# Reordering the last stage of a graph transformer layer: three batches of Newton steps, a Gelu half ahead of the token copy, and added products on TensorE

## The chip, the cores and the metric

One core of a Trainium2 chip runs the whole layer in one launch. The metric is the device time of one execution in microseconds (us). The kernel before takes 794.91 us, the median of three runs (792.89 to 796.22).

## What is computed

`x` holds 3125 nodes of 256 features; 50000 edges go from `src` to `dst`. The layer is

```python
xn = layernorm(x)
x  = x + graph_attention(xn, edges, edge_weight, W, a_src, a_dst) + linear_attention(xn, W_qkv, W_out, b_out)
z  = layernorm(x)                                # biased variance, eps 1e-5
w  = z @ wr + br                                 # one weight for each token
sel = indices of top_k(w, 1562)[:1561]           # ties go to the lower index
y  = (gelu(z[sel] @ w1 + b1) @ w2 + b2) * w[sel] # 256 -> 1024 -> 256, tanh Gelu
x  = x + (z + y where selected, z elsewhere)
```

## The kernel before, in words

Nodes lie in NB = 25 tiles of 128 (`t` counts tiles; a tile is called a token tile below). The first 594 us of the span project the nodes, gather and sum the edges in 49 groups, and work the linear attention in between; nothing of that is touched. The order on each engine is written out by hand, and the engines are tied by counting semaphores. Each engine runs its own program in order, so whatever stands behind a waiting instruction waits too.

The last stage, from `final_factors` on:

- **VectorE (DVE).** L1092 to L1098 make the denominators for all 25 tiles in four operations. `add_graph(base, n)` (L1106, L1110) divides the sums and adds them to `x`, then `statistics` (L805, L808) takes mean and variance. For a batch, ScalarE takes the square root (`deviation`, L651) and `invert` the reciprocal (L813). The batches are tile 0, tiles 1 to 4, and then `add_graph` four times and one root for tiles 5 to 24. `norm_tokens(t)` (L1116) writes the normalised tile, `weigh_tokens(t)` (L1123) its 128 weights. `take_output(t)` (L1130) takes the result of tile t out of PSUM; takes 0 to 4 stand between the norms, one each fourth tile.
- **TensorE (PE).** For each t: `up(t)` (L611, 32 products into 1024 hidden columns), `turn_tokens(t+1)` (L601, two transposes), `down(t-1)` (L624, 16 products). `down(t)` uses one of three PSUM buffers, so for t of 3 or more it waits for the take of t-3.
- **ScalarE (ACT).** `take_tokens` (L771) copies the turned tile; L786 is the Gelu of the hidden columns, two halves of four operations each. The order for t is: copy of t+1, first half, second half. The root for tiles 5 to 24 stands behind the Gelu of tile 3 and changes the function table there and back.
- **Ranks.** When all 25 tiles have their weights, PE turns them at the end of its iteration WT_AT = 7 (L638), ACT copies them, and SP writes them to memory and spreads them to all partitions (`wrow`). `rank_tokens(t)` counts on DVE, for each token of tile t, the weights that come before it (L1161 and L1164 over all 3125 together, L1165 for the ties in the tile, L1167 the sum, L1169 the weight or zero). The last loop of DVE is: take (or, for tiles 23 and 24, `write_output`, L1136) tile t, and from t = WT_AT + 1 on two ranks behind each.
- **GpSimd (POOL)** adds the normalised tile to `x` (L402), and, when tile t has its rank and its take, weights and adds it (L410, L412). For tiles 23 and 24 it makes only the base (L415, L417), and DVE's `write_output` adds the product to it. SP sends each tile out.

```python
for t in range(taken, NB):          # DVE, the last loop; taken is 5 before
    if t < DIRECT: take_output(t)   # DIRECT = 23
    else: write_output(t)
    if t == WT_AT + 1: dve.wait_ge(S["weights_spread"], 16)
    if t >= WT_AT + 1:
        for _ in range(min(2, NB - ranked)):
            rank_tokens(ranked); ranked += 1
```

Of the kernel before, what the change touches and what calls it, by code (L numbers as in the profile page):

```python
# [6 lines left out]
P = 128  # L7
F32 = mybir.dt.float32
BF16 = mybir.dt.bfloat16
I32 = mybir.dt.int32  # L10
U16 = mybir.dt.uint16
ALU = mybir.AluOpType
# [3 lines left out]
HEADS, OUT_F = 4, 64  # L16
MIX_HEADS, DIM_HEAD = 4, 32
NEG_SLOPE, LN_EPS, DEN_EPS = 0.2, 1e-5, 1e-10
# [5 lines left out]
BODY = 5  # L24
# [3 lines left out]
def gps_layer(nc, x_in, src_in, dst_in, ew_in, gw_in, gas_in, gad_in, wqkv_in, wout_in, bout_in,  # L28
# [20 lines left out]
    NB = -(-N // P)  # L49
    REST = N - (NB - 1) * P  # L50
    HF = HEADS * OUT_F
    ROW = HF + HEADS
# [30 lines left out]
    with ExitStack() as ctx:  # L83
        def sb(name, shape, dt=F32):
            return ctx.enter_context(nc.sbuf_tensor(name, shape, dt))
# [7 lines left out]
        acc = sb("acc", [P, NB, ROW])  # L93
# [81 lines left out]
        wrow = kT[:, :]  # L175
        junk = xnT[:, BODY:, :, :].rearrange("p b c n -> p (b c n)")
        wtT = sb("wtT", [NB, P])

# [2 lines left out]
        for name in ("constants_ready y_weighted gelu_table masks_ready k_padding_zero wqkv_loaded "  # L183
                     "block_iota_ready sp_go table_cast dst_masked gp_go dve_go act_go deviation_ready b_out_loaded "
                     "w_loaded late_weights_loaded a_loaded w_times_a w_a_ready stats_ready mean_var_ready "
                     "rstd_ready xn_ready xn_turned xnT_ready h_projected rows_staged attn_dst_taken "
                     "k_projected k_taken query_turned query_taken b_out_added dst_loaded table_steps tables_stored ranges_loaded "
                     "last_dst_loaded padding_loaded attn_dst_split kmax_steps k_exp ksum_steps pair_made "
                     "pair_taken context_summed context_taken c2_multiplied c2_taken m_multiplied m_taken mix_multiplied mix_added "
                     "edge_max parts_summed logit_sum logit_leaky logit_weighted max_turned running_max exp_ready messages_half messages_ready columns_last columns_block attn_dst_last "  # L190
                     "attn_dst_block onehot_half onehot_last onehot_block summed_last summed_block added_last added_block "
                     "added_first sums_split factor_last factor_block factor_first max_kept_first "
                     "max_kept_last max_kept_block final_factors denominator_steps x1_steps weight_ready "
                     "weights_turned weights_taken weights_stored weights_spread counted rank_steps xn2_added "
                     "xn2_ready output_based direct_out xn2_turned xn2T_ready hidden_ready gelu_ready y_ready y_taken out_staged "
                     "split_steps acc_zeroed iota_taken b1_turned b1_taken").split():
            S[name] = sem("s_" + name)
# [8 lines left out]

        exq = ps[:, 7, 256:256 + 4 * TILES].rearrange("p (k h) -> p k h", k=TILES)
        iotap = ps[:, 7, 384:512]
        FIRST_BATCHES = ((0, 1), (1, BODY - 1))
        WT_AT = 7  # L210
        DIRECT = NB - 2
        DLP = 10
        TABLES_AT, LISTS_AT = 9, (19,)
# [207 lines left out]
        def _(pe):  # L421
# [174 lines left out]
            def turn_tokens(t):  # L596
                pe.wait_ge(S["xn2_ready"], t + 1)
                if t >= 2:
                    pe.wait_ge(S["xn2T_ready"], t - 1)
                for kc in range(KC):  # L600
                    m = pe.transpose(ps[:, t % 2, kc * P:(kc + 1) * P], acc[:, t, kc * P:(kc + 1) * P], ident[:, :])  # L601
                m.then_inc(S["xn2_turned"], 1)
# [22 lines left out]
                m.then_inc(S["y_ready"], 1)  # L625

            pe.transpose(ps[:, 6, 0:FC], b1r[:, :], ident[0:FC, 0:FC]).then_inc(S["b1_turned"], 1)
            turn_tokens(0)
            for t in range(NB + 1):
                if t < NB:  # L630
# [11 lines left out]
        def _(act):  # L642
# [6 lines left out]
            def deviation(base, n, mvs):  # L649
                act.wait_ge(S["mean_var_ready"], mvs)  # L650
                act.activation(sd[:, base:base + n], mv[:, base:base + n, 1:2].rearrange("p a b -> p (a b)"), ACT.Sqrt, bias=eps[:, 0:1]).then_inc(S["deviation_ready"], 1)  # L651
# [115 lines left out]
            def take_tokens(t):  # L767
                act.wait_ge(S["xn2_turned"], t + 1)
                if t >= BODY:
                    act.wait_ge(S["hidden_ready"], 2 * (t - BODY + 1))  # L770
                act.activation(xnT[:, t % BODY, :, :], ps[:, t % 2, 0:D].rearrange("p (c n) -> p c n", c=KC), ACT.Copy).then_inc(S["xn2T_ready"], 1)  # L771

            for base, n in FIRST_BATCHES:
                deviation(base, n, NB + base + n)
                if base == 0:
                    take_tokens(0)
            act.activation(negR[:, 0:1], eps[:, 0:1], ACT.Gelu_apprx_tanh).then_inc(S["gelu_table"], 1)
            for t in range(NB):
                if t + 1 < NB:
                    take_tokens(t + 1)  # L780
                if t >= 2:
                    act.wait_ge(S["y_ready"], t - 1)
                for half in range(2):
                    act.wait_ge(S["hidden_ready"], 2 * t + 1 + half)
                    for c in range(half * FC // 2, (half + 1) * FC // 2):
                        m = act.activation(hT[:, t % 2, c, :], ps[:, 2 + half, (c % 4) * P:(c % 4 + 1) * P], ACT.Gelu_apprx_tanh, bias=b1[:, c:c + 1])  # L786
                    m.then_inc(S["gelu_ready"], 1)
                if t == BODY - 2:
                    deviation(BODY, NB - BODY, 2 * NB)
                if t == WT_AT:  # L790
                    act.wait_ge(S["weights_turned"], 1)
                    act.activation(wtT[:, :], ps[0:NB, 7, 0:P], ACT.Copy).then_inc(S["weights_taken"], 1)
# [3 lines left out]
        def _(dve):  # L796
# [13 lines left out]
            def invert(base, n, k):  # L810

                dve.wait_ge(S["deviation_ready"], k)
                dve.reciprocal(rstd[:, base:base + n], sd[:, base:base + n]).then_inc(S["rstd_ready"], 1)  # L813
                dve.wait_ge(S["rstd_ready"], k)
# [273 lines left out]


            dve.wait_ge(S["final_factors"], 1)  # L1090
            fb = Fin[:, :].unsqueeze(2).to_broadcast([P, NB, HEADS])
            dve.tensor_tensor(rden[:, 0, :, :], acc[:, 0:NB, HF:ROW], fb, ALU.mult).then_inc(S["denominator_steps"], 1)  # L1092
            dve.wait_ge(S["denominator_steps"], 1)
            dve.tensor_scalar(rden[:, 1, :, :], rden[:, 0, :, :], DEN_EPS, None, ALU.add).then_inc(S["denominator_steps"], 1)
            dve.wait_ge(S["denominator_steps"], 2)
            dve.reciprocal(rden[:, 0, :, :], rden[:, 1, :, :]).then_inc(S["denominator_steps"], 1)
            dve.wait_ge(S["denominator_steps"], 3)
            dve.tensor_tensor(rden[:, 1, :, :], rden[:, 0, :, :], fb, ALU.mult).then_inc(S["denominator_steps"], 1)  # L1098
            dve.wait_ge(S["denominator_steps"], 4)

            def add_graph(base, n):

                for j in range(n):
                    t = base + j
                    r = rden[:, 1, t, :].unsqueeze(2).to_broadcast([P, HEADS, OUT_F])
                    dve.tensor_tensor(gsc[:, j, :].rearrange("p (h o) -> p h o", h=HEADS), acc[:, t, 0:HF].rearrange("p (h o) -> p h o", h=HEADS), r, ALU.mult).then_inc(S["x1_steps"], 1)  # L1106
                dve.wait_ge(S["x1_steps"], 2 * base + n)
                for j in range(n):
                    t = base + j
                    dve.tensor_tensor(x[:, t, :], x[:, t, :], gsc[:, j, :], ALU.add).then_inc(S["x1_steps"], 1)  # L1110
                dve.wait_ge(S["x1_steps"], 2 * (base + n))
                statistics(base, n, NB + base)

            def norm_tokens(t):

                dve.tensor_scalar(acc[:, t, 0:D], x[:, t, :], mv[:, t, 0:1], rstd[:, t:t + 1], ALU.subtract, ALU.mult).then_inc(S["xn2_ready"], 1)  # L1116
# [18 lines left out]
                dve.wait_ge(S["output_based"], t - DIRECT + 1)  # L1135
                dve.scalar_tensor_tensor(out=ob[:, t % 4, :], in0=ps[:, 4 + t % 3, 0:D], scalar=mw[:, t:t + 1], in1=x[:, t, :], op0=ALU.mult, op1=ALU.add).then_inc(S["direct_out"], 1)  # L1136

            for k, (base, n) in enumerate(FIRST_BATCHES):
                add_graph(base, n)
                invert(base, n, len(NORMED) + 1 + k)  # L1140
                for t in range(base, base + n):
                    norm_tokens(t)
            for i in range(1, NB // BODY):
                add_graph(i * BODY, BODY)
            invert(BODY, NB - BODY, len(NORMED) + 1 + len(FIRST_BATCHES))
            for t in range(BODY, NB):
                norm_tokens(t)
                weigh_tokens(t - BODY)
                if t % 4 == 3:
                    take_output(t // 4 - 1)  # L1150
            for t in range(NB - BODY, NB):
                weigh_tokens(t)
            taken = NB // 4 - 1


            def rank_tokens(t):
# [47 lines left out]
```

## Time and profile before

| | before |
|---|---|
| median of three runs | 794.91 us |
| the profiled execution, its time | 797.97 us |
| its span | 796.2 us |
| busy in the span: PE, DVE, POOL, ACT | 634.0, 526.6, 453.1, 184.8 us |
| granted TensorE clock, mean | 0.854 |

The span is what the profile covers of that execution; 1.8 us of its time lie around it. The profiled execution is 0.4% above the median of the three runs, so differences are worked out within it and then put onto the median. In all rows times are counted from the start of the span, and L numbers are lines of the kernel before.

### The profile page before, as it was taken

What the parts mean: (1) busy time and instruction counts of PE and PEld (TensorE: products, weight loads), DVE (VectorE), ACT (ScalarE), POOL (GpSimd) and SP (SyncE); (2) the same over time, 40 slices, a digit from 0 to 9 for tenths busy, and PEclk for the clock granted to TensorE, in tenths of its full rate; (3) what the DMA queues carried; (4) which work ended last, traced back from release to release, by engine and by line L of the source; (5) the groups of instructions that cost most, each with busy time, mean ns of one, the idle gap of its engine ahead of it and who ended that gap; (6) DMA issues with size and microseconds to landing.
All of it is one profiled execution on the core that took longest, in us unless ns stands there. A gap on an engine that the chain in (4) does not pass through costs nothing.

```text
span 796.2 us, 12778 instructions
## 1 busy us (share of the span) xinstructions
PE 634.0 (80%) x3279; PEld 516.3 (65%) x3280; DVE 526.6 (66%) x1295; ACT 184.8 (23%) x651; POOL 453.1 (57%) x511
## 2 busy tenths in 40 slices
PE   3885777677787677889788789786658999999995
PEld 2652565565676566557566566655547899999994
DVE  8714565565556575565756675656649991999994
ACT  2533111111111211111112112202223523332331
POOL 4217777777677777667767677676702260343314
PEclk9997678888868988787969788868868999999998
DMA  7258455545455555445545445553400002001000
GB/s 224 85 126 248 124 135 135 136 135 135 123 135 133 134 135 134 103 116 135 132 111 138 115 124 134 120 132 102 108 1 1 1 2 84 28 27 34 30 19 29
DMA packets 61659, 81.61 MB, mean 103 GB/s; under 512 B 30893, under 2 KB 42299, under 8 KB 61469
## 3 DMA queue, kind: packets, MB, share of 16 engines
q0 software_dynamic: 18816, 52.21, 24.6%
q1 hardware_dynamic: 41597, 27.41, 12.7%
q10 hardware_dynamic: 1184, 1.18, 0.5%
q8 instruction: 37, 0.61, 0.3%
q14 instruction: 25, 0.20, 0.1%
HBM read 74.11 MB, written 6.64 MB: 101 GB/s over the span
## 4 chain that ended last, share of the span: by engine, by line
DVE 26%; PE 23%; POOL 22%; issue 19%; DMA 4%; DVEq 2%; ACT 1%; ACTq 1%; POOLq 0%; SPq 0%
POOL G L392 22%; PE ps L500 9%; DVE xnT L1161 5%; DVE xnT L1164 5%; DMA G<-htab,srcr 4%; PE ps L624 3%; PE ps L611 2%; PE ps L572 2%; PE ps L435 2%; DVE msg L950 1%; DVE stats L805 1%; DVE G L1106 1%; DVE x L1110 1%; PE ps L448 1%; PE ps L570 1%
## 5 line engine op out<-in xcount | busy, mean ns | idle before, releaser
L392 POOL DMA_INDIRECT G<-htab,srcr x392 | 374.6, 956 | 154.2 <-issue 129.8
L500 PE MATMUL ps<-msg,oh 128*128 128x260 f32 x784 | 249.2, 487 | 70.2 <-DVE oh L964 70.2
L500 PEld LDWEIGHTS ps<-msg,oh 128*128 128x128 f32 x784 | 191.7, 251 | 122.2 <-issue 80.3
L950 DVE TENSOR_TENSOR msg<-G,ps 128x1024 f32<-128x1024 f32 x98 | 119.1, 1215 | 9.6 <-ACT ps L728 4.5
L611 PEld LDWEIGHTS ps<-xnT,w 128*128 128x128 f32 x800 | 95.1, 195 | 3.9 <-issue 1.8
L611 PE MATMUL ps<-xnT,w 128*128 128x128 f32 x800 | 95.6, 279 | 2.1 <-ACT wide L786 1.6
L624 PE MATMUL ps<-w,wide 128*128 128x256 f32 x400 | 90.7, 380 | 2.4 <-DVE acc L1130 2.4
L624 PEld LDWEIGHTS ps<-w,wide 128*128 128x128 f32 x400 | 74.0, 190 | 12.2 <-issue 3.2
L410 POOL TENSOR_SCALAR G<-acc,mw 128x256 f32<-128x256 f32 x23 | 21.2, 923 | 94.0 <-DVE mw L1169 34.4
L727 ACT ACTIVATE msg<-et,negR 128x32 f32<-128x32 f32 x49 | 15.7, 321 | 228.2 <-DVE rj L945 220.1
L964 DVE TENSOR_TENSOR oh<-ps,dmod 128x512 f32<-128x512 f32 x96 | 65.7, 684 | 0.0
L710 ACT ACTIVATE hst<-ps,mask 128x260 f32<-128x260 f32 x48 | 20.3, 473 | 161.6 <-PE ps L500 161.6
L933 DVE TENSOR_TENSOR et<-et,G 128x32 f32<-128x32 f32 x49 | 9.5, 194 | 69.6 <-DMA G<-htab,srcr 68.4
L786 ACT ACTIVATE wide<-ps,b 128x128 f32<-128x128 f32 x200 | 54.2, 389 | 3.5 <-PE ps L611 3.4
L476 PE MATMUL ps<-ad,ohT 128*128 x584 | 43.9, 206 | 13.5 <-DVE ohT L919 7.7
L402 POOL TENSOR_TENSOR x<-x,acc 128x256 f32<-128x256 f32 x25 | 22.0, 885 | 55.8 <-DVE acc L1116 55.8
L476 PEld LDWEIGHTS ps<-ad,ohT 128*128 128x128 bf16 x584 | 39.9, 167 | 17.7 <-issue 16.2
L1164 DVE TENSOR_SCALAR_CACHE_REDUCE xnT<-kT,wtok 128x3125 f32<-128x3125 f32 (+24 forms) x25 | 46.6, 1866 | 0.0
L1161 DVE TENSOR_SCALAR_CACHE_REDUCE xnT<-kT,wtok 128x128 f32<-128x128 f32 (+23 forms) x24 | 44.9, 1872 | 0.0
L919 DVE TENSOR_SCALAR ohT<-dstb,nodeid 128x1024 bf16<-128x1024 uint16 x49 | 24.2, 493 | 29.1 <-issue 27.6
L945 DVE TENSOR_SCALAR_CACHE_REDUCE rj<-ps,negR 128x128 f32<-128x128 f32 x48 | 16.6, 347 | 39.6 <-PE ps L496 38.4
L496 PE MATMUL ps<-ident,rm 128*128 128x128 f32 x98 | 20.8, 294 | 22.7 <-DVE rm L939 22.6
(154 smaller groups left out, 706.1 us busy)
## 6 DMA issues: line engine op xcount, KB each, us to landing
dstb<-dstu_d SPq DMA_DIRECT2D x49, 256.0 KB
G<-htab,srcr POOLq DMA_INDIRECT x392
htab<-hst SPq DMA_DIRECT2D x25, 130.0 KB, 2.3
out<-G SPq DMA_DIRECT2D x24, 128.0 KB, 1.7
w<-in_L_ffn_w SPq DMA_DIRECT2D x4, 512.0 KB
kT<-w_d SPq DMA_DIRECT2D x1, 1600.0 KB, 6.4
x<-in_x SPq DMA_DIRECT2D x2, 640.0 KB, 9.5
srcr<-in_src SPq DMA_DIRECT2D x48, 4.0 KB
```

Source lines behind the costliest of these rows:

```text
L392: gp.indirect_dma_start(G[:, q % RING, k, :], None, htab, bass.IndirectOffsetOnAxis(ap=srcr[:, q, k:k + 1], axis=0)).then_inc(s_g[q % RING ...
L402: gp.tensor_tensor(x[:, t, :], x[:, t, :], acc[:, t, 0:D], ALU.add).then_inc(S["xn2_added"], 1)
L476: m = pe.matmul(ps[:, p, WP * k:WP * (k + 1)], ohT[:, columns, k:GE:TILES], ad3[:, bass.ds(b, 1), :, :].rearrange("p a j h -> p (a j h)"), ...
L500: m = pe.matmul(ps[:, 3, 0:ROW], oh[:, k, :], msg[:, k, :], start=(k == 0), stop=(k == TILES - 1))
L611: m = pe.matmul(ps[:, 2 + half, (c % 4) * P:(c % 4 + 1) * P], w1[:, kc, c * P:(c + 1) * P], xnT[:, t % BODY, kc, :], start=(kc == 0), stop ...
L624: m = pe.matmul(ps[:, 4 + t % 3, 0:D], hT[:, t % 2, c, :], w2[:, c, :], start=(c == 0), stop=(c == FC - 1))
L786: m = act.activation(hT[:, t % 2, c, :], ps[:, 2 + half, (c % 4) * P:(c % 4 + 1) * P], ACT.Gelu_apprx_tanh, bias=b1[:, c:c + 1])
L919: dve.tensor_scalar(ohT[:, 0, :], dstb[:, q, :], nodeid[:, bass.ds(last, 1)], None, ALU.is_equal).then_inc(S["columns_last"], 1)
L950: dve.tensor_tensor(msg[:, tiles, 0:HF].rearrange("p k (h o) -> p k h o", h=HEADS), G[:, q % RING, tiles, 0:HF].rearrange("p k (h o) -> p ...
L964: return dve.tensor_tensor(oh[:, tiles, :], iotap.unsqueeze(1).to_broadcast([P, HALF, P]), d.unsqueeze(2).to_broadcast([P, HALF, P]), ALU. ...
L1161: dve.tensor_scalar(junk[:, 0:lo], wrow[:, 0:lo], wt, 0.0, ALU.is_ge, ALU.add, accum_out=cnt[:, t, 0:1]).then_inc(S["counted"], 1)
L1164: dve.tensor_scalar(junk[:, lo:N], wrow[:, lo:N], wt, 0.0, ALU.is_gt, ALU.add, accum_out=cnt[:, t, 1:2]).then_inc(S["counted"], 1)
```

## The change

DVE makes the denominators in two parts (tiles 0 to 4, then 5 to 24). ScalarE takes the roots of tiles 0 and 1 alone, each as a batch; the other tiles come in three batches (2 to 4, 5 to 9, 10 to 24) whose inverse roots DVE works out itself, from an integer guess and three Newton steps, twelve small operations for a batch. Takes 0 to 3 stand between the graph additions of the last two batches, takes 4 to 6 between the norms; weights are made two tiles behind the norms. ScalarE copies tile t+1 between the two Gelu halves of tile t. PE runs 24 products of the identity with itself ahead of the first turn. WT_AT goes from 7 to 9. Below, the hunks that only declare tiles and semaphores are left out.

```diff
 
         exq = ps[:, 7, 256:256 + 4 * TILES].rearrange("p (k h) -> p k h", k=TILES)
         iotap = ps[:, 7, 384:512]
-        FIRST_BATCHES = ((0, 1), (1, BODY - 1))
-        WT_AT = 7
+
+        ROOTED = ((0, 1), (1, 1))
+        STEPPED = ((2, BODY - 2), (BODY, BODY), (2 * BODY, NB - 2 * BODY))
+        GUESS, NEWTON = 0x5F3759DF, 3
+        WARM = 24
+        WT_AT = 9
         DIRECT = NB - 2
         DLP = 10
         TABLES_AT, LISTS_AT = 9, (19,)
...
                 m.then_inc(S["y_ready"], 1)
 
             pe.transpose(ps[:, 6, 0:FC], b1r[:, :], ident[0:FC, 0:FC]).then_inc(S["b1_turned"], 1)
+
+            for _ in range(WARM):
+                pe.matmul(ps[:, 5, 0:P], ident[:, :], ident[:, :], start=True, stop=True)
             turn_tokens(0)
             for t in range(NB + 1):
                 if t < NB:
...
                     act.wait_ge(S["hidden_ready"], 2 * (t - BODY + 1))
                 act.activation(xnT[:, t % BODY, :, :], ps[:, t % 2, 0:D].rearrange("p (c n) -> p c n", c=KC), ACT.Copy).then_inc(S["xn2T_ready"], 1)
 
-            for base, n in FIRST_BATCHES:
+            for base, n in ROOTED:
                 deviation(base, n, NB + base + n)
                 if base == 0:
                     take_tokens(0)
             act.activation(negR[:, 0:1], eps[:, 0:1], ACT.Gelu_apprx_tanh).then_inc(S["gelu_table"], 1)
             for t in range(NB):
-                if t + 1 < NB:
-                    take_tokens(t + 1)
                 if t >= 2:
                     act.wait_ge(S["y_ready"], t - 1)
                 for half in range(2):
...
                     for c in range(half * FC // 2, (half + 1) * FC // 2):
                         m = act.activation(hT[:, t % 2, c, :], ps[:, 2 + half, (c % 4) * P:(c % 4 + 1) * P], ACT.Gelu_apprx_tanh, bias=b1[:, c:c + 1])
                     m.then_inc(S["gelu_ready"], 1)
-                if t == BODY - 2:
-                    deviation(BODY, NB - BODY, 2 * NB)
+                    if half == 0 and t + 1 < NB:
+                        take_tokens(t + 1)
                 if t == WT_AT:
                     act.wait_ge(S["weights_turned"], 1)
                     act.activation(wtT[:, :], ps[0:NB, 7, 0:P], ACT.Copy).then_inc(S["weights_taken"], 1)
...
 
 
             dve.wait_ge(S["final_factors"], 1)
-            fb = Fin[:, :].unsqueeze(2).to_broadcast([P, NB, HEADS])
-            dve.tensor_tensor(rden[:, 0, :, :], acc[:, 0:NB, HF:ROW], fb, ALU.mult).then_inc(S["denominator_steps"], 1)
-            dve.wait_ge(S["denominator_steps"], 1)
-            dve.tensor_scalar(rden[:, 1, :, :], rden[:, 0, :, :], DEN_EPS, None, ALU.add).then_inc(S["denominator_steps"], 1)
-            dve.wait_ge(S["denominator_steps"], 2)
-            dve.reciprocal(rden[:, 0, :, :], rden[:, 1, :, :]).then_inc(S["denominator_steps"], 1)
-            dve.wait_ge(S["denominator_steps"], 3)
-            dve.tensor_tensor(rden[:, 1, :, :], rden[:, 0, :, :], fb, ALU.mult).then_inc(S["denominator_steps"], 1)
-            dve.wait_ge(S["denominator_steps"], 4)
+            def denominators(lo, n, done):
+                part_of = slice(lo, lo + n)
+                f = Fin[:, part_of].unsqueeze(2).to_broadcast([P, n, HEADS])
+                dve.tensor_tensor(rden[:, 0, part_of, :], acc[:, part_of, HF:ROW], f, ALU.mult).then_inc(S["denominator_steps"], 1)
+                dve.wait_ge(S["denominator_steps"], done + 1)
+                dve.tensor_scalar(rden[:, 1, part_of, :], rden[:, 0, part_of, :], DEN_EPS, None, ALU.add).then_inc(S["denominator_steps"], 1)
+                dve.wait_ge(S["denominator_steps"], done + 2)
+                dve.reciprocal(rden[:, 0, part_of, :], rden[:, 1, part_of, :]).then_inc(S["denominator_steps"], 1)
+                dve.wait_ge(S["denominator_steps"], done + 3)
+                dve.tensor_tensor(rden[:, 1, part_of, :], rden[:, 0, part_of, :], f, ALU.mult).then_inc(S["denominator_steps"], 1)
+                dve.wait_ge(S["denominator_steps"], done + 4)
 
             def add_graph(base, n):
...
                 dve.wait_ge(S["output_based"], t - DIRECT + 1)
                 dve.scalar_tensor_tensor(out=ob[:, t % 4, :], in0=ps[:, 4 + t % 3, 0:D], scalar=mw[:, t:t + 1], in1=x[:, t, :], op0=ALU.mult, op1=ALU.add).then_inc(S["direct_out"], 1)
 
-            for k, (base, n) in enumerate(FIRST_BATCHES):
+            def invert_by_steps(base, n, done):
+
+                s = slice(base, base + n)
+                dve.wait_ge(S["mean_var_ready"], NB + base + n)
+                dve.tensor_scalar(vr[:, s], mv[:, s, 1:2].rearrange("p a b -> p (a b)"), LN_EPS, None, ALU.add).then_inc(S["newton_steps"], 1)
+                dve.wait_ge(S["newton_steps"], done + 1)
+                dve.tensor_scalar(gi[:, s], vr[:, s].bitcast(I32), 1, None, ALU.arith_shift_right).then_inc(S["newton_steps"], 1)
+                dve.wait_ge(S["newton_steps"], done + 2)
+                dve.tensor_scalar(yr[:, 0, s].bitcast(I32), gi[:, s], -1.0, float(GUESS), ALU.mult, ALU.add).then_inc(S["newton_steps"], 1)
+                dve.wait_ge(S["newton_steps"], done + 3)
+                for k in range(NEWTON):
+                    last = k == NEWTON - 1
+                    dve.scalar_tensor_tensor(out=yr[:, 1, s], in0=yr[:, 0, s], scalar=-0.5, in1=yr[:, 0, s], op0=ALU.mult, op1=ALU.mult).then_inc(S["newton_steps"], 1)
+                    dve.wait_ge(S["newton_steps"], done + 4 + 3 * k)
+                    dve.tensor_tensor(yr[:, 1, s], yr[:, 1, s], vr[:, s], ALU.mult).then_inc(S["newton_steps"], 1)
+                    dve.wait_ge(S["newton_steps"], done + 5 + 3 * k)
+                    dve.scalar_tensor_tensor(out=rstd[:, s] if last else yr[:, 0, s], in0=yr[:, 1, s], scalar=1.5, in1=yr[:, 0, s], op0=ALU.add, op1=ALU.mult).then_inc(S["newton_steps"], 1)
+                    dve.wait_ge(S["newton_steps"], done + 6 + 3 * k)
+
+            denominators(0, BODY, 0)
+            for k, (base, n) in enumerate(ROOTED):
                 add_graph(base, n)
                 invert(base, n, len(NORMED) + 1 + k)
-                for t in range(base, base + n):
+                norm_tokens(base)
+            denominators(BODY, NB - BODY, 4)
+
+            taken = 0
+            for k, (base, n) in enumerate(STEPPED):
+                for lo in range(base, base + n, BODY):
+                    add_graph(lo, min(BODY, n))
+                    if lo >= 2 * BODY:
+                        for _ in range(2 if lo == 2 * BODY else 1):
+                            take_output(taken)
+                            taken += 1
+                invert_by_steps(base, n, k * (3 + 3 * NEWTON))
+                for t in range(base, min(base + n, 2 * BODY)):
                     norm_tokens(t)
-            for i in range(1, NB // BODY):
-                add_graph(i * BODY, BODY)
-            invert(BODY, NB - BODY, len(NORMED) + 1 + len(FIRST_BATCHES))
-            for t in range(BODY, NB):
-                norm_tokens(t)
-                weigh_tokens(t - BODY)
-                if t % 4 == 3:
-                    take_output(t // 4 - 1)
-            for t in range(NB - BODY, NB):
-                weigh_tokens(t)
-            taken = NB // 4 - 1
+                    weigh_tokens(t - 2)
+            for t in range(2 * BODY, NB + 2):
+                if t < NB:
+                    norm_tokens(t)
+                weigh_tokens(t - 2)
+                if t % 6 == 4:
+                    take_output(taken)
+                    taken += 1
 
 
             def rank_tokens(t):
```

## Rows read from the trace of the kernel before

**Rows 1.** The page, the chain that ended last, shares by engine.
```profile
DVE 26%; PE 23%; POOL 22%; issue 19%; DMA 4%; DVEq 2%; ACT 1%; ACTq 1%; POOLq 0%; SPq 0%
```

**Rows 2.** Windows, the rank phase: length, busy PE, PEld, DVE, ACT, POOL, PEclk, DMA.
```profile
675.00:784.00 109.00, 108.21 (x744) 101.50 (x742) 107.26 (x212) 36.52 (x134) 34.69 (x42) 1.00 0.08 26
```

**Rows 3.** Timeline, from the last take before the ranks: start, us, instruction, idle.
```profile
674.55 0.42 DVE L1130 TENSOR_TENSOR acc<-ps,b2b 128x256 f32<-128x256 f32 x1 [6.82 <-PE ps L624]
674.90 3.47 DVE L1164 TENSOR_SCALAR_CACHE_REDUCE xnT<-kT,wtok 128x3125 f32<-128x3125 f32 x1
...
678.68 0.16 DVE L1167 TENSOR_REDUCE rank<-cnt 128x1 f32<-128x3 f32 x1
678.88 0.16 DVE L1169 SCALAR_TENSOR_TENSOR mw<-rank,wtok 128x1 f32<-128x1 f32 x1
...
683.16 0.42 DVE L1130 TENSOR_TENSOR acc<-ps,b2b 128x256 f32<-128x256 f32 x1
691.89 0.42 DVE L1130 TENSOR_TENSOR acc<-ps,b2b 128x256 f32<-128x256 f32 x1
```

**Rows 4.** Groups by shape, two forms of L1161: busy us, mean ns, idle.
```profile
L1161 DVE TENSOR_SCALAR_CACHE_REDUCE xnT<-kT,wtok 128x3072 f32<-128x3072 f32 x1 | 3.4, 3403 | 0.0
L1161 DVE TENSOR_SCALAR_CACHE_REDUCE xnT<-kT,wtok 128x256 f32<-128x256 f32 x1 | 0.5, 472 | 0.0
```

**Rows 5.** Timeline, from the last rank to the end.
```profile
783.53 0.16 DVE L1169 SCALAR_TENSOR_TENSOR mw<-rank,wtok 128x1 f32<-128x1 f32 x1
784.27 0.92 POOL L410 TENSOR_SCALAR G<-acc,mw 128x256 f32<-128x256 f32 x1 [2.74 <-DVE acc L1130]
...
790.39 0.72 POOL L417 TENSOR_TENSOR x<-G,x 128x256 f32<-128x256 f32 x1
791.22 0.48 DVE L1136 SCALAR_TENSOR_TENSOR G<-ps,mw,x 128x256 f32<-128x256 f32 x1 [1.22 <-POOL x L417]
```

**Rows 6.** Timeline, around take 0 and down(3).
```profile
632.39 0.47 DVE L1123 CUSTOM_DVE_ANT_0 wprod<-acc,wrb,brb 128x256 f32<-128x256 f32 x1
...
633.52 0.47 DVE L1123 CUSTOM_DVE_ANT_0 wprod<-acc,wrb,brb 128x256 f32<-128x256 f32 x1
...
633.93 0.41 DVE L1130 TENSOR_TENSOR acc<-ps,b2b 128x256 f32<-128x256 f32 x1
...
634.49 3.69 PE L624 MATMUL ps<-w,wide 128*128 128x256 f32 x16 [1.44 <-DVE acc L1130]
```

**Rows 7.** The chain in order of time, PE in its steady run: start, us.
```profile
638.18 3.57 PE ps L611 x32
641.97 3.46 PE ps L624 x16
```

**Rows 8.** Timeline, the front of the stage.
```profile
591.57 0.23 PE L627 MATMUL ps<-ident,b1r 8*128 8x8 f32 x1
...
594.19 0.26 DVE L1092 TENSOR_TENSOR rden<-acc,Fin 128x100 f32<-128x100 f32 x1
...
594.73 0.78 DVE L1096 RECIPROCAL rden<-rden 128x100 f32<-128x100 f32 x1
...
597.76 0.16 DVE L813 RECIPROCAL rstd<-sd 128x1 f32<-128x1 f32 x1 [0.36 <-ACT sd L651]
597.96 0.41 DVE L1116 TENSOR_SCALAR acc<-x,mv,rstd 128x256 f32<-128x256 f32 x1
...
599.59 5.88 PE L611 MATMUL ps<-xnT,w 128*128 128x128 f32 x32 [0.47 <-ACT xnT L771]
```

**Rows 9.** The chain in order of time, DVE's graph additions.
```profile
598.38 1.88 DVE G L1106 x4
...
618.84 1.66 DVE G L1106 x5
...
624.53 1.66 DVE G L1106 x5
```

**Rows 10.** Windows, PE alone, the front: length, busy, PEclk, DMA.
```profile
594.00:604.00 10.00, 5.10 (x23) 0.50 0.01 2
```

More of the change, by code:

```diff
@@ L177, in gps_layer @@
         wtT = sb("wtT", [NB, P])
+        vr = sb("vr", [P, NB])
+        yr = sb("yr", [P, 2, NB])
+        gi = sb("gi", [P, NB], I32)
         S = {}
@@ L192, in gps_layer @@
                      "added_first sums_split factor_last factor_block factor_first max_kept_first "
-                     "max_kept_last max_kept_block final_factors denominator_steps x1_steps weight_ready "
+                     "max_kept_last max_kept_block final_factors denominator_steps newton_steps x1_steps weight_ready "
                      "weights_turned weights_taken weights_stored weights_spread counted rank_steps xn2_added "
```

## The prediction, made before the changed kernel ran

> **What bounds the kernel now.** I read the shares of the chain first: DVE 26%, PE 23%, POOL 22% [rows 1]. An average over 796 us doesn't say which of them the last 200 us hang on, so I cut the last stage into stretches. Two of them carry the argument.
>
> In the rank phase DVE and PE are both full: in a window of 109.0 us DVE is busy for 107.26 and PE for 108.21, at clock 1.00 [rows 2]. Who sets the pace is told by the distance of two takes. PE needs 3.57 us for an up and 3.46 for a down; with the turn between them (641.97 - 638.18 = 3.79) a token tile costs PE 3.79 + 3.46 = 7.25 us [rows 7]. DVE's takes stand 691.89 - 683.16 = 8.73 us apart [rows 3]: two ranks and a take. So DVE is slower than PE there and sets the end; PE only lives off results that lie ready. The phase begins at take 8, at 674.55, which had waited 6.82 us for PE's down(8); the first rank starts right behind it, at 674.90, without a gap, so the spread weights were there already and PE's result was what came last [rows 3]. It ends with the last rank's L1169 at 783.53 + 0.16 = 783.69 [rows 5]. Its length is 783.69 - 674.55 = 109.1 us: 13 takes of 0.42 and 25 ranks of (109.1 - 5.5) / 25 = 4.15 us.
>
> Behind it stands a tail. Takes 21 and 22 were still to be made, and POOL had four tiles to do: it starts at 784.27 and ends at 790.39 + 0.72 = 791.11, and the last write ends at 791.22 + 0.48 = 791.70 [rows 5]. The span ends 4.5 us later (796.2).
>
> At the front, take 0 stands on DVE behind all 25 graph additions, at 633.93, and down(3) waited for it: 1.44 us idle, start at 634.49 [rows 6]. From there PE runs without a gap to down(8). So the start of the ranks hangs on take 0, and before that DVE sets the end too.
>
> **The change, part by part.** The end is: (start of the take after which ranks begin) + 109.1 + tail.
>
> *Where take 0 comes (DVE from 594.19 on).* Small operations: a reciprocal of 100 columns costs 0.78, of one column 0.16 [rows 8]; by a straight line 0.28 for the 20 columns of five tiles and 0.66 for 80. The other three denominator operations are 0.26 for 100 columns; I take 0.18 and 0.24. With some 0.03 between them: 0.9 for tiles 0 to 4 and 1.45 for the rest. Before, one tile from 594.19 to its norm at 597.96 took 3.77, of which 1.65 are denominators, so addition, statistics, ScalarE's root and reciprocal take 2.1. Five tiles of additions and statistics take 624.53 - 618.84 = 5.7 [rows 9]; beside POOL's work the first product is slower (four in 1.88 where five take 1.66, so 0.55 more), for which I add 0.5 to a batch. A norm and a weight beside POOL come every 633.52 - 632.39 = 1.13 [rows 6]. A Newton step isn't in the trace. The nearest rows are L1167 and L1169, 0.16 each and 0.20 apart with a semaphore between them [rows 3]; between 0.16 and 0.29 (the 100-column operation with its gap), I take 0.20, so 12 x 0.20 = 2.4 for a batch (1.9 to 3.5).
> In order: denominators 0.9 and tile 0 2.1, 597.2; its norm 0.4 and tile 1 with POOL beside it 2.6, its norm 0.4, 600.6; denominators 1.45, 602.1; three additions 3.6, 605.7; steps, 608.1; three norms with weights 3.4, 611.5; five additions 6.2, 617.7; steps, 620.1; five norms 5.65, 625.8; five additions 6.2, 632.0; take 0, 632.4. Before, take 0 ended at 634.34 and down(3) started 0.15 later. Now down(3) starts at 632.5, 2.0 us earlier. That is all that the front gives: ten additions moved behind take 0 (11.4 us) pay for two Newton batches (4.8) and the two norms and five weights moved ahead of it, and little more.
>
> *Later takes.* Take 1 ends at 632.8, take 2 at 638.9, take 3 at 645, take 4 at 649, take 6 at 662; down(4) to down(9) want takes 1 to 6 at 639.8, 647.0, 654.3, 661.5, 668.8 and 676.0. No wait. The last weight is made at about 666 (645 + 2.4 of steps + 15 x 1.13 + two weights), and PE turns the weights behind down(8), at 672. No wait either.
>
> *WT_AT 7 to 9.* This is the part that decides. The ranks now begin behind take 10, not take 8, and take 10 needs down(10): two token tiles of 7.25 us later on PE. DVE, which is the slower engine from there on, idles for them. The take before the ranks starts at 674.55 - 2.0 + 14.5 = 687.0, 12.5 us later. The ranks are the same instructions, two to a take, 13 takes in both kernels: 109.1 us, end at 796.1. With WT_AT = 9 the last rank falls behind take 22, not 20, so takes 21 and 22 lie inside.
>
> *The tail.* POOL has only tile 24's base to make behind the last rank: 0.1 + 0.92 + 0.72 and two gaps make 1.9, then the write, 0.11 + 0.48, so 2.5 us in place of 791.70 - 783.69 = 8.0. It saves 5.5. The last DMA stays at 4.5.
>
> *Sum.* +12.5 - 5.5 = +7.0 us: span 803.2, and 794.91 + 7.0 = **801.9 us** on the median.
>
> *The rest costs nothing here.* 24 products of the shape of an up's take 24 x 3.57 / 32 = 2.7 us at the full clock, about 5.7 at the low one (up(0) took 5.88 for 32, most of it at 0.50 [rows 8, 10]); they start at 591.8 behind L627 and end by 597.5, before tile 0's norm. They could save up to 5.88 - 3.57 = 2.3 us of up(0). But turn(2) waits for norm 2 (608.5), and down(3) for take 0, so a faster up(0) only makes PE wait longer for DVE. The Gelu half ahead of the copy is of the same kind: it lets up(1) start earlier, into the same wait. The root for tiles 5 to 24 with its two table loads goes; PE's gap there was take 0's, so it hid nothing.
>
> *The skill against the trace.* L1161 takes 3403 ns for 3072 elements and 472 for 256: 2931 / 2816 = 1.04 ns an element [rows 4]. The Trainium skill (VectorE: DVE Perf Modes, "The perf-mode tier table") has a tensor-scalar operation on fp32 in SBUF at two elements a cycle, 1227 ns for 2048; by it a rank would cost little more than half, DVE would not be the bound, and the last rival below would be the forecast. The trace disagrees for this form, which also sums, so the sum goes by the row.
>
> **The rivals.**
> 1. *PE never waits for DVE at the front.* If DVE were some 3.6 us faster than my list, down(3) would go at PE's own pace: up(0) from 598.9, up(1) from 603.5, down(0) from 607.3, down(10) from 679.8, take 10 at 683.4. Then +8.9 - 5.5 = +3.4: 798.3 us, within 0.5%. For it: DVE's gaps in my list are estimates. Against: 3.6 of 38 us is more than their sum at the lower bounds (Newton 1.0, contention 1.5). It is also the floor: the added products and the Gelu order can't bring more.
> 2. *DVE is slower at the front*: Newton steps at their upper bound (2.2 us more before take 0) and all contention doubled (1.5). down(3) at 636, +10.7: 805.6 us.
> 3. *The other side: PE sets the end, not DVE.* If a rank cost under 3.7 us instead of 4.15, the phase would end before PE's down(24), at 632.5 + 20 x 7.25 + 2 x 3.5 = 784.5, and the end would be 784.6 + 0.6 + 4.5 = 789.7, 6.5 us earlier: 788.4 us. The point is 3.7 us a rank. For it: PE is as full as DVE in the window [rows 2]. Against: 8.73 between takes against 7.25, and the same rank instructions stand in both kernels.
> 4. *The change doesn't reach the stage it names*: the 594 us before it move by more than its effect, with nothing edited there. The three runs lie 3.3 us apart, so it is small.
>
> **How the numbers follow.** Forecast (+5.0 to +9.0, so 799.9 to 803.9) 0.66; rival 1, 0.10; rival 2, 0.14; rival 3, 0.04; rival 4, 0.06 (faster 0.01, same 0.03, slower 0.02). 0.5% is 4.0 us, about what a measurement of this kernel can tell from no change. Faster 0.05, same 0.13, slower 0.82. The range goes from rival 1's floor less 1 us, 797.3, to rival 2, 805.6.
>
> **What would show it.** Right: take 0 ends near 632.4 and down(3) starts behind it after an idle of 1 to 2 us; the first L1164 at about 687.4, straight behind take 10, which waited for down(10); takes 8.73 apart and 109 us to the last rank; one POOL base behind it; last write 2.5 us later. A clock of 1.00 in up(0) with no gain at down(3) would show that the added products only lengthen a wait. Wrong: a first rank before 683, a rank under 4 us, or PE's down(24) as the last to end.

## The result, and the profile after

The changed kernel is slower: 805.55 us (median of four runs, 798.47 to 810.31) against 793.90 (four runs of the kernel before, 791.26 to 796.22), a ratio of 1.0136 with a 95% interval of 1.0085 to 1.0187. The forecast was 801.9, and 797.3 to 805.6 as the range; the measured median lies 0.05 us inside its upper edge. Timed a second time (e5 below) the same kernel stands at 1.0102 (1.0061 to 1.0143). The ratios leave out three executions that ran over 1.5% longer than the fastest of their kernel: 1844 us (before), 2677 us (e3) and 796.87 us (e9).

The profiled execution took 808.24 us, with a span of 806.4. The last stage begins with the first denominator operation, so I count from there. The timeline of the changed kernel, from that operation to down(3) (start, us, instruction, idle before it):

```profile
597.23 0.18 DVE L1102 TENSOR_TENSOR rden<-acc,Fin 128x20 f32<-128x20 f32 x1
...
601.69 3.84 PE L618 MATMUL ps<-xnT,w 128*128 128x128 f32 x32 [0.47 <-ACT xnT L781]
...
609.15 0.17 DVE L1152 TENSOR_SCALAR vr<-mv 128x3 f32<-128x3 f32 x1
...
611.54 0.41 DVE L1126 TENSOR_SCALAR acc<-x,mv,rstd 128x256 f32<-128x256 f32 x1
...
612.01 0.44 PE L608 MATMUL ps<-ident,acc 128*128 128x128 f32 x2 [1.95 <-DVE acc L1126]
...
634.81 0.72 DVE L1140 TENSOR_TENSOR acc<-ps,b2b 128x256 f32<-128x256 f32 x2
635.35 3.69 PE L631 MATMUL ps<-w,wide 128*128 128x256 f32 x16 [1.17 <-DVE acc L1140]
```

The stage starts at 597.23, 3.04 us later than before's 594.19 [rows 8], and of the instructions ahead of it only the 24 products are new (PE starts them at 594.76, behind its last work there). A batch of Newton steps lasts 611.54 - 609.15 = 2.39 us. PE waits 1.95 us for norm 2 and 1.17 us for take 0 (the row at 634.81 holds takes 0 and 1 together), and down(3) starts 635.35 - 597.23 = 38.1 us into the stage; before it was 634.49 - 594.19 = 40.3 [rows 6]. This is the whole gain of the front, 2.2 us.

The same kernel where the ranks begin and where they end:

```profile
689.91 0.42 DVE L1140 TENSOR_TENSOR acc<-ps,b2b 128x256 f32<-128x256 f32 x1 [6.82 <-PE ps L631]
690.26 3.46 DVE L1203 TENSOR_SCALAR_CACHE_REDUCE xnT<-kT,wtok 128x3125 f32<-128x3125 f32 x1
...
698.51 0.42 DVE L1140 TENSOR_TENSOR acc<-ps,b2b 128x256 f32<-128x256 f32 x1
...
799.24 0.16 DVE L1208 SCALAR_TENSOR_TENSOR mw<-rank,wtok 128x1 f32<-128x1 f32 x1
799.33 0.48 DVE L1146 SCALAR_TENSOR_TENSOR G<-ps,mw,x 128x256 f32<-128x256 f32 x1
799.57 0.92 POOL L422 TENSOR_SCALAR G<-b2b,mw 128x256 f32<-128x256 f32 x1 [0.63 <-issue]
800.57 0.72 POOL L424 TENSOR_TENSOR x<-G,x 128x256 f32<-128x256 f32 x1
801.40 0.48 DVE L1146 SCALAR_TENSOR_TENSOR G<-ps,mw,x 128x256 f32<-128x256 f32 x1 [1.59 <-POOL x L424]
```

The first row is take 10, which has again waited 6.82 us for PE as take 8 did [rows 3], but 92.7 us into the stage instead of 80.4: 12.3 us later. To the end of the last rank it is 799.40 - 689.91 = 109.5 us (109.1 before). Behind it POOL makes one base, and the last write ends at 801.88, 2.5 us later instead of 8.0 [rows 5]: 5.5 us saved. Together +12.3 + 0.4 - 5.5 = +7.2: the stage is 806.4 - 597.23 = 209.2 us long, and 796.2 - 594.19 = 202.0 before.

### The profile page after: what moved, and what is told of

It reads as the page before. It is cut to its first block, busy times and chain, and to the rows that moved or that the text cites. A ratio compares the mean times of both kernels' runs of the same rounds, so it can differ in the third digit from the quotient of the medians.

```text
span 806.4 us, 12910 instructions
## 1 busy us (share of the span) xinstructions
PE 636.1 (79%) x3327; PEld 518.4 (64%) x3328; DVE 533.1 (66%) x1334; ACT 185.0 (23%) x648; POOL 453.4 (56%) x511
## 4 chain that ended last, share of the span: by engine, by line
PE 28%; DVE 26%; issue 17%; POOL 16%; DMA 8%; DVEq 3%; ACT 1%; ACTq 1%; SPq 0%; POOLq 0%
POOL G L399 15%; PE ps L507 13%; DMA G<-htab,srcr 6%; DVE xnT L1200 5%; DVE xnT L1203 5%; PE ps L631 3%; PE ps L618 3%; DVE msg L958 2%; PE ps L442 2%; PE ps L579 2%; DVEq L247 1%; DMA avec<-in_L_gnn_a_dst 1%; DVE oh L972 1%; PE ps L455 1%; PE ps L577 1%
## 5 line engine op out<-in xcount | busy, mean ns | idle before, releaser
L618 PEld LDWEIGHTS ps<-xnT,w 128*128 128x128 f32 x800 | 93.0, 192 | 2.7 <-ACT xnT L781 1.4
L618 PE MATMUL ps<-xnT,w 128*128 128x128 f32 x800 | 93.6, 275 | 0.9 <-ACT xnT L781 0.9
L794 ACT ACTIVATE wide<-ps,b 128x128 f32<-128x128 f32 x200 | 57.0, 371 | 90.1 <-PE ps L618 90.1
L953 DVE TENSOR_SCALAR_CACHE_REDUCE rj<-ps,negR 128x128 f32<-128x128 f32 x48 | 16.6, 346 | 39.8 <-PE ps L503 39.6
```

The lines of the kernel that those rows point to most:

```text
L618: m = pe.matmul(ps[:, 2 + half, (c % 4) * P:(c % 4 + 1) * P], w1[:, kc, c * P:(c + 1) * P], xnT[:, t % BODY, kc, :], start=(kc == 0), stop ...
```

## The experiments

The stage length of the profiled execution decides here: two executions of the changed kernel (the second is e5) both have 209.2 us. The ratios (five rounds, but three for e7 and e8) stand beside it, and in every row the interval holds the difference of the stages, taken over before's median. "Into the stage" is counted from the first denominator operation.

| kernel | first denominator | span | stage | take ahead of the ranks, into the stage | ratio to before (95%) |
|---|---|---|---|---|---|
| before | 594.19 | 796.2 | 202.0 | 80.4 | |
| changed | 597.23 | 806.4 | 209.2 | 92.7 | 1.0136 (1.0085, 1.0187) |
| e1 | 591.11 | 802.1 | 211.0 | 94.8 | 1.0127 (1.0101, 1.0153) |
| e2 | 591.08 | 796.8 | 205.7 | 85.8 | 1.0065 (1.0039, 1.0092) |
| e3 | 586.24 | 795.4 | 209.2 | 92.7 | 1.0097 (1.0069, 1.0125) |
| e4 | 590.23 | 788.0 | 197.8 | 73.1 | 0.9938 (0.9914, 0.9962) |
| e5 | 586.14 | 795.3 | 209.2 | 92.7 | 1.0102 (1.0061, 1.0143) |
| e6 | 587.65 | 784.5 | 196.9 | 72.6 | 0.9934 (0.9905, 0.9963) |
| e7 | 590.32 | 799.6 | 209.3 | 87.7 | 1.0093 (1.0060, 1.0125) |
| e8 | 589.15 | 798.3 | 209.2 | 92.7 | 1.0096 (1.0061, 1.0132) |
| e9 | 591.88 | 787.8 | 195.9 | 71.7 | 0.9915 (0.9890, 0.9939) |

**e1, WT_AT alone.**

```diff
-        WT_AT = 7
+        WT_AT = 9
```

> The kernel before with WT_AT at 9 in place of 7, nothing else. My theory: the point at which the ranks begin is what costs; they start behind take 10, two token tiles of 7.25 us later, and the tail gets 5.5 us shorter: last stage +9.0 us, so slower than before by about 9 us, with the first L1164 at about 495 us from the first denominator less 400 (95 us behind it, 80.7 before). Rival: the Newton batches and the moved takes cost the time and WT_AT only names a place; then this kernel stands within 2 us of before.

The kernel before, with this one number changed, has a stage of 211.0 us, 9.0 more. This part alone costs more than the whole change; with WT_AT at 9, the rest of the change gives 1.8 us back. In the other order the parts are worth something else (e7).

**e2 and e7, the changed kernel with WT_AT = 8 and 7.**

> The changed kernel with WT_AT at 8 in place of 9. My theory: ranks one token tile earlier (-7.25 us), one take and two more POOL tiles behind the last rank (+3.7 us): 3.5 us faster than the changed kernel, the last stage 205.7 us from the first denominator to the end of the span. PE waits under 0.5 us for the last weight. Rival: the weights come late and WT_AT = 9 was needed; then PE stalls behind down(7) for several us and the time is that of the changed kernel or worse.

205.7 us as expected, 3.5 less than the changed kernel. PE waits 0.20 us for the last weight behind down(7), so WT_AT = 9 wasn't needed for that.

> The changed kernel with WT_AT at 7 as before, so that what is left of the change is its front. My theory: the front makes the last weight about 8 us later after the first denominator than before, PE waits some 7.4 us for it behind down(6), and the ranks begin behind a take 8 at 85.9 us from the first denominator (80.4 before, 92.7 in the changed kernel): last stage 207.8 us, 5.8 us more than before. So moving WT_AT answers a delay that the front makes. Rival: the front alone is harmless and the stage is within 2 us of before.

Half met. PE's wait is there, as long as expected (timeline of e7, PE):

```profile
650.23 3.62 PE L631 MATMUL ps<-w,wide 128*128 128x256 f32 x16
661.27 0.41 PE L648 MATMUL ps<-ident,wtok 128*25 128x128 f32 x1 [7.42 <-DVE wtok L1133]
661.48 5.60 PE L618 MATMUL ps<-xnT,w 128*128 128x128 f32 x32
```

The stage is 209.3, not 207.8, because the wait of 7.42 us has a price behind it: up(8) takes 5.60 us in place of 3.73. The windows of e7 (length, busy PE, granted clock, DMA share, GB/s) show why:

```profile
653.00:656.00 3.00, 0.85 (x4) 1.00 0.00 0
656.00:659.00 3.00, 0.00 (x0) 0.92 0.00 0
659.00:662.00 3.00, 0.73 (x4) 0.50 0.00 0
662.00:664.00 2.00, 2.00 (x11) 0.50 0.03 6
664.00:666.00 2.00, 2.00 (x14) 0.66 0.86 301
```

The clock fell from 2.4 to 1.2 GHz (1.00 to 0.50) during the wait and came back only in the middle of up(8). I had left these 1.9 us out. The Trainium skill (TensorE: Matmul & The Clock Gate, "Part 1: The HAM clock gate") says that the throttled state is the default and activity releases it; the rows agree. So moving WT_AT does answer a delay that the front makes: the last weight is made 70.9 us into the stage, and 62.5 before (656.66 - 594.19).

This run also shows that the parts of the change don't add up. The front alone, with WT_AT left at 7, costs 209.3 - 202.0 = 7.3 us; going from there to 8 gives 3.6 back, and going on to 9 loses 3.5 again. WT_AT = 9 alone costs 9.0 (e1). Both together cost 7.2. PE turns the weights at a fixed place in its order and stands still there until the last one is made: with this front, 7 is too early a place, and 9 puts the ranks off for nothing.

**e3 and e8, the added products and the Gelu half, each taken out of the changed kernel.** e3 leaves the 24 products out; e8 is:

```diff
             for t in range(NB):
+                if t + 1 < NB:
+                    take_tokens(t + 1)
...
-                    if half == 0 and t + 1 < NB:
-                        take_tokens(t + 1)
```

> The changed kernel without the 24 products ahead of the first turn. My theory: up(0) takes 5.9 us in place of 3.8 at the low clock, PE's wait for norm 2 shrinks from 1.95 us to about 0, down(3) still waits for take 0: the last stage within 0.3 us of the changed kernel. Rival: the products pay; then the stage is 2 us longer.

> The changed kernel with ScalarE's order as before (copy of tile t+1, then both Gelu halves). My theory: up(1) starts about 1.1 us later, inside PE's wait for norm 2, and the last stage is within 0.3 us of the changed kernel's. Rival: the half ahead of the copy pays for every tile; then the stage is longer by several us.

Both stages are 209.2 us, as the changed kernel's. In e3 up(0) is slow, PE doesn't wait for norm 2, and it waits less for take 0 (timeline of e3, PE):

```profile
590.94 6.43 PE L618 MATMUL ps<-xnT,w 128*128 128x128 f32 x32 [0.47 <-ACT xnT L779]
...
624.33 3.69 PE L631 MATMUL ps<-w,wide 128*128 128x256 f32 x16 [0.48 <-DVE acc L1138]
```

6.43 us against 3.84, and yet down(3) starts 624.33 - 586.24 = 38.1 us into the stage as in the changed kernel; only its idle before it is 0.48 and not 1.17. In e8 PE waits 0.85 us for norm 2 instead of 1.95, and down(3) again starts 627.26 - 589.15 = 38.1 us into the stage:

```profile
627.26 3.69 PE L631 MATMUL ps<-w,wide 128*128 128x256 f32 x16 [1.17 <-DVE acc L1140]
```

**e5, the changed kernel again.**

> The changed kernel itself once more, to separate what it does in the last stage from the 594 us ahead of it. Its last stage is 7.2 us longer than before's by the two traces; its median was 11.7 us higher. My theory: the other 4.5 us are chance of the part that was not edited, whose length differs from one execution to the next by several us in every kernel; so the ratio comes out near 1.009 (+7.2 us) and not near 1.0136. Rival: the new tiles and the semaphore shift something ahead of the stage for good; then it stays at +11 us or more.

The ratio came out at 1.0102, 8.1 us on before's 793.74. The two profiled executions of one and the same kernel begin the last stage at 597.23 and 586.14 us and have the same stage of 209.2. The 11 us between them lie ahead of the stage. Nor do the other profiled executions point to a lasting shift ahead of the stage: the column of the first denominator has a mean of 590.0 us over the six executions of the changed kernel and its variants, and 591.0 over the five of the kernel before and its variants. So the first median's excess is most likely chance. This isn't shown beyond doubt: the two intervals overlap, and a shift of a few us isn't excluded. What varies ahead of the stage was not looked into.

**e4, the ranks behind take 7.** The kernel before, with:

```diff
-                if t == WT_AT + 1:
+                if t == WT_AT:
                     dve.wait_ge(S["weights_spread"], 16)
-                if t >= WT_AT + 1:
+                if t >= WT_AT:
```

> The kernel before, with the ranks begun behind take 7 (wait for the spread weights there, two ranks from t = 7 on) in place of take 8; WT_AT stays 7. My theory: the spread weights lie ready some 6 us before take 8, so the first rank starts about 6.7 us earlier and the last ends at 776.9 on the scale of the trace of before; then PE's down(24) sets the end: 3.5 us faster than before. Rival: the wait before the first rank is the spread itself, and nothing is gained.

Faster: a stage of 197.8 us, 4.2 less where 3.5 were expected, and 0.9938. The first rank waits only 0.32 us for the weights (timeline of e4):

```profile
663.33 0.42 DVE L1130 TENSOR_TENSOR acc<-ps,b2b 128x256 f32<-128x256 f32 x1 [6.93 <-PE ps L624]
664.07 3.46 DVE L1164 TENSOR_SCALAR_CACHE_REDUCE xnT<-kT,wtok 128x3125 f32<-128x3125 f32 x1 [0.32 <-issue]
...
783.08 0.48 DVE L1136 SCALAR_TENSOR_TENSOR G<-ps,mw,x 128x256 f32<-128x256 f32 x1 [2.25 <-PE ps L624]
```

The last rank ends 182.6 us into the stage (189.5 before), and the last write now waits 2.25 us for PE: PE sets the end, as expected. So only 4.2 of the 6.9 us by which the ranks end earlier reach the end.

**e6 and e9, versions to beat both.** e9 is e4 with take 0 moved ahead, the weights turned between the halves of up(8), and a single rank instead of two behind takes 12, 19 and 20; e6 has the change's 24 products and Gelu order besides. The old turn of the weights at the end of iteration 7 goes.

```diff
                 add_graph(i * BODY, BODY)
+                if i == 3:
+                    weigh_tokens(0)
+                    take_output(0)
...
-                weigh_tokens(t - BODY)
+                weigh_tokens(t - BODY + 1)
                 if t % 4 == 3:
-                    take_output(t // 4 - 1)
+                    take_output(t // 4)
...
+                    if t == WT_AT + 1 and half == 0:
+                        pe.wait_ge(S["weight_ready"], NB)
+                        pe.transpose(ps[0:NB, 7, 0:P], wtok[:, :], ident[:, :]).then_inc(S["weights_turned"], 1)
...
-                    for _ in range(min(2, NB - ranked)):
+                    for _ in range(min(1 if t in (12, 19, 20) else 2, NB - ranked)):
```

> A version meant to beat both: the kernel before with the ranks begun behind take 7, the 24 products and the Gelu half ahead of the copy as in the change, take 0 (with weight 0) behind the fourth group of graph additions, the weights turned between the halves of up(8), one rank in place of two behind takes 12, 19 and 20; no Newton steps. Norms 1 to 4 come early here, so the two edits on PE and ScalarE are not hidden behind a norm: down(3) starts 3.6 us earlier than before. My theory: PE sets the end, last stage 194.5 us, 7.5 us faster than before. Rival: the products and the Gelu order bring nothing anywhere; then down(3) moves by take 0 alone (1.5 us) and the stage is 196.5 us or more.

A miss by 2.4 us: 196.9. With norm 1 out of the way I had expected the products and the Gelu half to pay. Timeline of e6, PE:

```profile
592.81 3.84 PE L611 MATMUL ps<-xnT,w 128*128 128x128 f32 x32 [0.47 <-ACT xnT L773]
...
598.08 0.44 PE L601 MATMUL ps<-ident,acc 128*128 128x128 f32 x2 [1.43 <-DVE acc L1118]
...
600.24 5.46 PE L611 MATMUL ps<-xnT,w 128*128 128x128 f32 x32 [1.72 <-ACT xnT L773]
605.76 3.62 PE L627 MATMUL ps<-w,wide 128*128 128x256 f32 x16
```

up(0) is fast, PE then idles 1.43 us for norm 1 and 1.72 for ScalarE, and up(1) takes 5.46 us; the granted clock, 1.00 up to 600, was 0.50 from 602 to 604. down(0) starts 18.1 us into the stage, 17.2 in e9. The slow stretch was moved from up(0) to up(1). down(3) starts 39.8 us into the stage, 0.5 earlier than in before and not 3.6.

> e6 without the 24 products and with ScalarE's order as before, so only DVE's and the weights' order differ from the kernel before. In e6 the products made up(0) fast, PE then stood idle 1.43 and 1.72 us for norm 1 and for ScalarE, and up(1) ran at the low clock: down(0) started 18.1 us behind the first denominator, 17.0 in the kernel before. My theory: without them down(0) is back at 17.0, down(3) at 38.7 without a wait, and the last stage is 195.9 us, 1 us shorter than e6's 196.85 and 6.1 shorter than before's. Rival: e6's slow up(1) is not owed to them (another place of the clock's change in that one execution); then the stage is as long as e6's or longer.

195.9 us, as expected, and 0.9915 (0.9890 to 0.9939). Timeline of e9:

```profile
605.20 3.81 PE L611 MATMUL ps<-xnT,w 128*128 128x128 f32 x32 [1.60 <-ACT wide L786]
...
609.07 3.62 PE L627 MATMUL ps<-w,wide 128*128 128x256 f32 x16
...
666.15 3.47 DVE L1167 TENSOR_SCALAR_CACHE_REDUCE xnT<-kT,wtok 128x3125 f32<-128x3125 f32 x1 [2.18 <-issue]
...
775.59 7.07 PE L627 MATMUL ps<-w,wide 128*128 128x256 f32 x32
...
782.82 0.48 DVE L1136 SCALAR_TENSOR_TENSOR G<-ps,mw,x 128x256 f32<-128x256 f32 x1 [1.22 <-POOL x L417]
```

down(0) starts 609.07 - 591.88 = 17.2 us into the stage, 0.9 earlier than in e6, and the stages differ by the same 0.9. The two kernels differ in the products and in the Gelu order together, so which of them costs this isn't shown. The ranks wait 2.18 us here for the weights, which are turned later than in e4; but PE's last product ends at 782.66, 0.16 us ahead of the last write, so taking this wait away could gain only about 0.1 us (an estimate from these rows; not tried). Against e4 the stage is 1.9 us shorter, of which 1.4 are there at take 7 (71.7 against 73.1); which edit gave the rest no run separates. e9 has the lowest median of this study, 786.81 us against 793.62, but its ratio's interval overlaps with those of e4 and e6: what sets it apart is the stage alone.

## Why the prediction was right, point by point

- *DVE sets the end, from the take ahead of the ranks on.* Shown by e1 and e2, which move that take and nothing in the ranks, and by the 109.1 to 109.5 us from that take to the last rank in before, the changed kernel, e1 to e5, e7 and e8.
- *The front gives 2.0 us.* 2.2 measured. The list of DVE's operations held: 12 steps in 2.39 us for 2.4; take 0 started 634.81 - 597.23 = 37.6 us into the stage, forecast 632.0 - 594.2 = 37.8. Some of this is luck in single terms: the second part of the denominators took 1.94 us for 1.45, and the eight norms with weights 3.00 and 5.28 for 3.4 and 5.65, which cancels.
- *WT_AT costs 14.5 us at the take and the tail gives back 5.5.* 9.0 by e1 alone, 9.0 forecast. What the prediction left out is what the front does without it: it has the last weight at 666 but doesn't say that PE would stand still for it with WT_AT at 7 (7.42 us in e7). The sum doesn't need this, since WT_AT is 9 in it.
- *The sum, +7.0 us.* The stage shows +7.2. The median moved by 11.7; the 4.5 us beyond the stage aren't explained by the mechanism, and that 805.55 still lies inside the range, by 0.05 us, is luck. By e5 they are most likely chance ahead of the stage. *Rival 4*, that this part moves by more than the change's effect (0.06), didn't come for the median, but two single executions of one kernel lie 11 us apart. The spread that I judged by, three runs 3.3 us apart, was too small a sample: eleven profiled executions begin the stage at 586.1 to 597.2 us.
- *The products and the Gelu half cost and bring nothing.* Shown by e3 and e8. One size was wrong: I took 2.7 us at full clock for the 24 products, but such a product leaves two records in the trace. The 32 records of an up are 16 products, and the 16 of a down are 8, where the text ahead of the prediction says 32 and 16 products. The 24 took 5.62 us in 48 records at granted clock 1.00, and ended 0.4 us ahead of the first turn.
- *Rival 1, the floor,* did not come: PE waited 1.95 and 1.17 us. *Rival 2* didn't either: down(3) started 38.1 us into the stage, not 42. *Rival 3* (PE sets the end) didn't come in the changed kernel; it became true in e4, where the ranks began earlier, and nearly so in e9.
- *A rank costs 1.04 ns an element* [rows 4]. In the changed kernel the form of 3072 elements takes 3.40 us too. The Trainium skill (VectorE: DVE Perf Modes, "The perf-mode tier table") has two elements a cycle for `tensor_scalar` on fp32 in SBUF. That row doesn't name a form that also sums; the ranks show that this form doesn't reach its rate. What the prediction calls the last rival there is rival 3.

## What to carry to other kernels

When two engines are both full, find the one whose own period is longer, and ask what the start of its long phase waits for; then an edit is priced by what it does to that start. Here the start hung on program order: a take that waited 6.8 us for PE stood ahead of ranks whose data lay ready. Letting the ranks begin one take earlier, and changing nothing else, gained 4.2 us (e4); the change, which let them begin two takes later and reordered much in front of them, lost 7.2.

Parts that answer one another can't be priced one by one: the front alone cost 7.3 us, the new place of the weights alone 9.0, both together 7.2. Work that keeps TensorE's clock up pays only if TensorE isn't held up by a neighbour next: here it bought a longer wait (e3 against the changed kernel), or the clock fell one operation later (e6).

## What the runs showed of the hardware that I had not expected

Idle times of 1.43 and 1.72 us on PE with a turn of 0.44 us between them cost e6 the clock in up(1) (5.46 us for 3.84), while the changed kernel kept 1.00 through a wait of 1.95 us, and in its second execution (e5) up(2) behind the same wait took 3.73 us again. The slow up(1) of e6 is one execution, so how much of it is chance stays open. The changed kernel's part ahead of the last stage took 586.1 us in one execution and 597.2 in another.
